# A new order of instructions for the first and the last batch of a fused transformer block

### What is the reference?

```python
def s4d_kernel(log_dt, B, inv_A_real, A_imag, x):          # state space kernel, length 1024
    dt = exp(log_dt); A = -exp(inv_A_real) + 1j * A_imag    # 128 channels, 64 states
    C = B * x * (exp(A * dt) - 1) / A
    return 2 * einsum('chn,hnl->chl', C, exp(A * dt * arange(1024))).real

def attention(x):                                           # 16 batches, 128 rows, 32 heads of 32
    q, k, v = rotary(x @ wq.T), rotary(x @ wk.T), x @ wv.T
    p = softmax(where(causal, q @ k.T * 32 ** -0.5, -1e30))
    return (p @ v) @ wo.T

def ffn(x):                                                 # int8 rows, int8 weights
    s = max(abs(x), axis=1) / 127
    q = clip(round(x / s), -127, 127)
    return (q @ qweight_t) * s * wscale + bias

h = s4d_kernel(...)                                         # (16, 128, 1024), float32
h = h + attention(layernorm(h))
h = h + ffn(layernorm(h))
```

### What does the change do?

Every engine gets a written-out order for batch 0, and the loop starts at batch 1. The last chunk's value product goes in two pieces: its first half stays ahead of batch 0's queries, its second half comes behind batch 0's first keys; both now land in the `ops` banks instead of `pj`. Scores of batch 0 stand between two pieces of a query or key product. Of the eight tiles of output weights, four are split in batch 0 and four in batch 1 (before: all in batch 0), and the first projection waits for the tile that it reads instead of for all eight. The broadcasts of `wscale` and `bias` go from wave 2 to wave 6 of batch 1. In the last batch the three remaining weightings of the batch before are together, its second output half is turned before wave 3, its maxima stand ahead of more normalisations, and the quantisation and feed-forward product of batch 13 come behind the last maximum and the last weighting. The semaphores of the output weights' second load are those of their first, with a count of 32.

```diff
+        def values_bank(n, hf):
+            return ops[:, hf].rearrange("p k t -> p (k t)") if n == LAST_ROWS else pj[:, hf]
@@ projected
-                    pe.wait_ge(out_low, NA)
+                    pe.wait_ge(out_low, max(ks) + 1)
@@ sync, batch 0 (and i == 1)
-                    if i == 0 and w < 4:
-                        load_out(W_OUT[4 + w:5 + w])
+                    if i == 1 and w < 3:
+                        load_out(W_OUT[5 + w:6 + w])
+                    if i == 1 and w == 3:
+                        load_residual(0)
...
-                    if w == 2 and i == 1:
+                    if w == 6 and i == 1:
                         sp.wait_ge(out_low, NA)
                         sp.dma_start(wsc[:], wscale...
@@ sync, last batch
+            outputs_turned(LAST - 1, 1)
+            probabilities_turned(LAST, 3)
             load_values(LAST, 1)
-            probabilities_turned(LAST, 3)
-            outputs_turned(LAST - 1, 1)
             load_residual(LAST)
-            quantised_turned(LAST - 2)
-            for w in range(4, 7):
+            for w in range(4, 6):
                 probabilities_turned(LAST, w)
             outputs_turned(LAST, 0)
-            probabilities_turned(LAST, 7)
+            for w in range(6, WAVES):
+                probabilities_turned(LAST, w)
+            quantised_turned(LAST - 2)
             outputs_turned(LAST, 1)
@@ vector, batch 0
-            for hf in range(2):
-                values_low(dve, LAST_ROWS, hf)
+            values_low(dve, LAST_ROWS, 0)
             queries_rotated(0, 0)
             keys_rotated(0, 0)
+            values_low(dve, LAST_ROWS, 1)
+            for w in range(3):
+                maxima(0, w)
             queries_rotated(0, 1)
-
-            for i in range(LAST):
+            maxima(0, 3)
+            keys_rotated(0, 1)
+            out_lows(W_OUT[0:1])
+            queries_rotated(1, 0)
+            out_lows(W_OUT[1:2])
+            normalise(0, 0)
+            for w in range(4, 6):
+                maxima(0, w)
+            keys_rotated(1, 0)
+            maxima(0, 6)
+            normalise(0, 1)
+            maxima(0, 7)
+            normalise(0, 2)
+            queries_rotated(1, 1)
+            normalise(0, 3)
+            out_lows(W_OUT[2:4])
+            normalise(0, 4)
+
+            for i in range(1, LAST):
@@ vector, last batch
-            maxima(LAST, 0)
-            normalise(LAST - 1, 5)
-            maxima(LAST, 1)
+            for w in range(2):
+                maxima(LAST, w)
             keys_rotated(LAST, 1)
             maxima(LAST, 2)
-            normalise(LAST - 1, 6)
+            for w in range(5, WAVES):
+                normalise(LAST - 1, w)
             maxima(LAST, 3)
-            normalise(LAST - 1, 7)
             residual_normed(LAST - 2)
             row_largest(LAST - 2)
-            quantise(LAST - 2)
             normalise(LAST, 0)
             maxima(LAST, 4)
             normalise(LAST, 1)
-            maxima(LAST, 5)
-            normalise(LAST, 2)
-            maxima(LAST, 6)
-            normalise(LAST, 3)
+            for w in range(5, 7):
+                maxima(LAST, w)
+            for w in range(2, 4):
+                normalise(LAST, w)
             maxima(LAST, 7)
+            quantise(LAST - 2)
             residual(LAST - 1, 0)
@@ tensor, batch 0
-            for hf in range(2):
-                values(pe, LAST_ROWS, xt, hf)
-            pe.wait_ge(v_low, 2 * LAST_ROWS + 1)
+            first, second = range(4), range(4, NA)
+            values(pe, LAST_ROWS, xt, 0)
+            pe.wait_ge(v_low, 2 * NEXT_LAST + 1)
             queries(0, 0)
-            pe.wait_ge(v_low, 2 * LAST_ROWS + 2)
+            pe.wait_ge(v_low, 2 * NEXT_LAST + 2)
             keys(0, 0)
+            values(pe, LAST_ROWS, xt, 1)
             pe.wait_ge(q_rot, 1)
-            queries(0, 1)
+            queries(0, 1, first)
             scores(0, 0)
+            queries(0, 1, second)
             pe.wait_ge(k_rot, 1)
             keys(0, 1)
-
-            for i in range(LAST):
+            pe.wait_ge(q_rot, 2)
+            queries(1, 0)
+            pe.wait_ge(v_low, 2 * NCH)
+            weigh(0, 0)
+            pe.wait_ge(k_rot, 2)
+            keys(1, 0, first)
+            scores(0, 1)
+            keys(1, 0, second)
+            weigh(0, 1)
+            pe.wait_ge(q_rot, 3)
+            queries(1, 1)
+            for w in range(2, 4):
+                weigh(0, w)
+            pe.wait_ge(k_rot, 3)
+            keys(1, 1, first)
+            weigh(0, 4)
+            keys(1, 1, second)
+
+            for i in range(1, LAST):
@@ tensor, last batch
-            for w in range(5, 7):
+            for w in range(5, WAVES):
                 weigh(LAST - 1, w)
             pe.wait_ge(k_rot, 2 * NB)
-            projected(LAST - 1, 0, first)
-            weigh(LAST - 1, 7)
-            projected(LAST - 1, 1, first)
+            for hf in range(2):
+                projected(LAST - 1, hf, first)
             scores(LAST, 1)
             for w in range(2):
                 weigh(LAST, w)
             projected(LAST - 1, 0, second)
-            for w in range(2, 4):
+            weigh(LAST, 2)
+            projected(LAST - 1, 1, second)
+            for w in range(3, 7):
                 weigh(LAST, w)
-            projected(LAST - 1, 1, second)
-            for hf in range(2):
-                weigh(LAST, 4 + hf)
-                pe.wait_ge(op_taken, 2 * (LAST - 1) + hf + 1)
-                ffn(LAST - 2, hf)
-            weigh(LAST, 6)
             pe.wait_ge(p_rdy, WAVES * LAST + 6)
             projected(LAST, 0, first)
             weigh(LAST, 7)
+            for hf in range(2):
+                pe.wait_ge(op_taken, 2 * (LAST - 1) + hf + 1)
+                ffn(LAST - 2, hf)
             projected(LAST, 1, first)
```

More of the change, by code:

```diff
@@ L249, in values_high @@
             need(act, v_stored, 32 * n)
-            act.activation(vh[:, 16 * hf:16 * hf + 16, 0:HD], pj[:, hf].rearrange("p (j d) -> p j d", d=HD), ACT.Copy,
+            act.activation(vh[:, 16 * hf:16 * hf + 16, 0:HD], values_bank(n, hf).rearrange("p (j d) -> p j d", d=HD), ACT.Copy,
                            scale=V_SHIFT / X_SCALE).then_inc(v_high, 1)
@@ L256, in values_low @@
             hh = slice(16 * hf, 16 * hf + 16)
-            dve.scalar_tensor_tensor(out=vl[:, hh], in0=pj[:, hf].rearrange("p (j d) -> p j d", d=HD), scalar=V_SHIFT / X_SCALE,
+            dve.scalar_tensor_tensor(out=vl[:, hh], in0=values_bank(n, hf).rearrange("p (j d) -> p j d", d=HD), scalar=V_SHIFT / X_SCALE,
                                      in1=vh[:, hh, 0:HD], op0=ALU.mult, op1=ALU.subtract).then_inc(v_low, 1)
@@ L274, in values @@
             need(pe, v_low, 2 * (n - 1) + hf + 1)
-            product(pe, V, hf, pj[:, hf], lambda k: turned[:, 0, k], lambda k: turned[:, 1, k], v_full)
+            product(pe, V, hf, values_bank(n, hf), lambda k: turned[:, 0, k], lambda k: turned[:, 1, k], v_full)
         xs_rows = xs[:].rearrange("p r n -> p (r n)")
@@ L320, in vit_block @@
             k_full, k_taken = sem("k_full"), sem("k_taken")
-            out_in = [sem(f"out_in{n}") for n in range(NA)]
+            out_in = w_in[O * NA:]
             params_in, ones_rdy = sem("params_in"), sem("ones_rdy")
@@ L980, in _ @@
             normed_turned(0)
+            store_values(sp, NEXT_LAST)
             for n, words in enumerate(w8_words):
                 sp.dma_start(words, w8.rearrange("(k p) n -> p k n", p=P)[:, 4 * n:4 * n + 4]).then_inc(w8_in, 16)
-            store_values(sp, NEXT_LAST)
             load_out(W_OUT[0:2])
+            queries_turned(0, 0)
+            keys_turned(0, 0)
             store_values(sp, LAST_ROWS)
-            queries_turned(0, 0)
+            normed_turned(1)
             for hf in range(2):
                 load_values(0, hf)
-            keys_turned(0, 0)
-            normed_turned(1)
+            for w in range(2):
+                probabilities_turned(0, w)
             queries_turned(0, 1)
-            load_out(W_OUT[2:4])
-            for i in range(LAST):
+            probabilities_turned(0, 2)
+            load_out(W_OUT[2:3])
+            probabilities_turned(0, 3)
+            keys_turned(0, 1)
+            normed_turned(2)
+            queries_turned(1, 0)
+            load_out(W_OUT[3:4])
+            for w in range(4, 6):
+                probabilities_turned(0, w)
+            keys_turned(1, 0)
+            for w in range(6, WAVES):
+                probabilities_turned(0, w)
+            queries_turned(1, 1)
+            load_values(1, 0)
+            load_out(W_OUT[4:5])
+            outputs_turned(0, 0)
+            for i in range(1, LAST):
                 for w in range(WAVES):
@@ L1005, in _ @@
                     if w == 2:
-                        if i:
-                            outputs_turned(i - 1, 1)
-                            load_values(i, 1)
+                        outputs_turned(i - 1, 1)
```

(127 more changed lines are left out.)

### What did one profiled run look like?

The page is one execution under the profiler, slowest core; times in us unless marked ns, Lnnn a source line. Parts: engine busy times, 40 slices in busy tenths (PEclk is TensorE's granted clock), DMA queues, the critical chain, the costliest instruction groups (busy, mean ns, idle before and its releaser), DMA issues.

```text
span 986.8 us, 18965 instructions
## 1 busy us (share of the span) xinstructions
PE 885.4 (90%) x6976; PEld 452.4 (46%) x6976; DVE 732.0 (74%) x1398; ACT 493.9 (50%) x1053; POOL 477.1 (48%) x531
## 2 busy tenths in 40 slices
PE   1639999999989959999999999999999999999675
PEld 0224655655544425444544544454445444544332
DVE  7998869986521476677787687777876877878865
ACT  6873426755521565455455554454554555555410
POOL 3182224656632334355464654654555646546541
PEclk9889999999999979999999999999999999999898
DMA  9926656566565688978988998888899879987942
GB/s 338 391 84 173 183 181 192 162 203 185 150 188 180 154 160 157 183 133 173 164 142 159 165 160 155 151 160 162 131 171 164 148 161 161 154 167 144 169 86 64
DMA packets 370458, 165.49 MB, mean 168 GB/s; under 512 B 324160, under 2 KB 352576, under 8 KB 370368
## 3 DMA queue, kind: packets, MB, share of 16 engines
q1 hardware_dynamic: 370368, 164.30, 75.4%
HBM read 50.87 MB, written 33.69 MB: 86 GB/s over the span
## 4 chain that ended last, share of the span: by engine, by line
PE 49%; DVE 8%; DMA 5%; POOL 4%; ACT 2%; SPq 2%; issue 2%; DVEq 0%; ACTq 0%
PE pj L264 40%; PE pj L1483 4%; DMA xs<-x_dram 2%; PE sc L1462 2%; DVE negmax L1191 1%; DVE sc L1189 1%; POOL wt L1061 1%; PE ops L1472 1%; ACT pr L1359 1%; PE sc L264 1%; PE ops L1474 1%; DMA wt<-wt 1%; PE ops L1473 1%; SPq L942 1%; DMA xt<-x_dram 1%
## 5 line engine op out<-in xcount | busy, mean ns | idle before, releaser
L264 PE MATMUL pj<-wt,xt 128*128 128x512 f16 x1488 | 337.9, 384 | 24.0 <-DMA xt<-xs 20.5
L1359 ACT ACTIVATE pr<-sc,negmax 128x128 f32<-128x128 f32 x512 | 146.2, 368 | 207.6 <-DVE negmax L1193 207.5
L1061 POOL TENSOR_TENSOR wt<-pr,wt 128x512 f16<-128x512 f32 x128 | 152.7, 1193 | 198.2 <-ACT wt L1363 198.2
L264 PEld LDWEIGHTS pj<-wt,xt 128*128 128x128 f16 x1488 | 142.9, 99 | 194.7 <-DMA xt<-xs 23.0
L264 PE MATMUL pj<-wt,ot 128*128 128x512 f16 x768 | 175.9, 383 | 7.9 <-DMA ot<-osp 5.1
L264 PE MATMUL pj<-wt,xs 128*128 128x512 f16 x768 | 174.2, 381 | 1.8 <-DMA xs<-x_dram 1.6
L1061 POOL TENSOR_TENSOR qs<-qr,qs 128x512 f16<-128x512 f32 x64 | 86.0, 1344 | 96.3 <-ACT qs L1352 80.6
L264 PEld LDWEIGHTS pj<-wt,ot 128*128 128x128 f16 x768 | 73.0, 98 | 92.9 <-DMA ot<-osp 5.2
L264 PEld LDWEIGHTS pj<-wt,xs 128*128 128x128 f16 x768 | 72.6, 98 | 85.5 <-issue 4.1
L1169 DVE SCALAR_TENSOR_TENSOR qr<-pj,coef,sinp 128x256 f32<-128x256 f32 x64 | 30.8, 481 | 89.9 <-ACT sinp L1340 46.9
L1191 DVE TENSOR_REDUCE negmax<-sc 128x4 f32<-128x512 f32 x128 | 88.5, 691 | 4.4
(11 more groups left out here) (170 smaller groups left out, 1369.5 us busy)
## 6 DMA issues: line engine op xcount, KB each, us to landing
kl<-k_dram SPq DMA_DIRECT2D x22, 512.0 KB, 3.3
k_dram<-kst SPq DMA_DIRECT2D x32, 256.0 KB, 3.4
x_dram<-xs SPq DMA_DIRECT2D x15, 512.0 KB, 3.6
vh_dram<-vh SPq DMA_DIRECT2D x16, 264.0 KB, 3.7
vh<-vh_dram SPq DMA_DIRECT2D x32, 132.0 KB, 2.6
wt<-in_L_attn_wv SPq DMA_DIRECT2D x8, 512.0 KB, 7.3
wt<-in_L_attn_wk SPq DMA_DIRECT2D x8, 512.0 KB, 15.1
wt<-in_L_attn_wq SPq DMA_DIRECT2D x8, 512.0 KB, 8.8
```

Source lines behind the costliest of these rows:

```text
L264: last = pe.matmul(bank, a(k), wt[:, m, k, hf, part], start=(k, n) == (0, 0), stop=(k, n) == (NA - 1, 2))
L1061: pool.tensor_tensor(out_, full, high, ALU.subtract).then_inc(done, 1)
L1359: last = act.activation(pr[:, g % 2, j], sc[:, w % 4, j], ACT.Exp, bias=negmax[:, w, j:j + 1])
```

### How long did it take before?

| | |
|---|---|
| median of three runs | 990.7 us (989.35 to 990.86) |
| profiled execution | 988.62 us, span 986.8 us |
| busy in the span: TensorE (PE) | 885.4 us, 90% |
| VectorE (DVE) | 732.0 us, 74% |
| ScalarE (ACT) | 493.9 us, 50% |
| GpSimd (POOL) | 477.1 us, 48% |
| DMA queue q1, share of 16 engines | 75.4% |

### What happened to the run time?

The edit saved 1.0% of the run time.

| | before | after |
|---|---|---|
| median | 990.8 us | 980.8 us (four runs, 980.13 to 984.21) |
| ratio | | 0.990, 95% interval 0.9882 to 0.9918 |
| profiled execution | 988.6 us, span 986.8 us | 984.2 us, span 982.4 us |

The profiled execution of after was the longest of its four, and that of before was shorter than the four behind its median, so the two spans differ by 4.4 us where the medians differ by 10.0.

A forecast was written before the change was run, and what follows sets the result against it. The prediction took TensorE as gapless in the steady batches, so only its waits and clock in the opening and close could change: 990.7 - 9 - 5 = 976.7 us, said as 977, range 968 to 987.

The forecast's parts named there:

- The time can only move in the opening and the close: Steady batches: TensorE has no gap and its work is unchanged, so only stretches around batch 0 and the last batch move.
- The opening gives back 9 of 15.5 us: Around batch 0: of 12.4 us of TensorE waits plus at most 3.1 us of clock, 9 us come back.
- the 12.4 us that the prediction counted: Opening, TensorE's waits: exponentials 2.6 us, VectorE's normalisation 3.5 us, turned probabilities 6.3 us.
- The softmax chain over the engines remains as a wait: Opening: the chain through VectorE, ScalarE, GpSimd and the turning DMA remains, so 9 of 15.5 us are expected.
- The close gives back 5 us: Around the last batch: turning an output half before wave 3 opens about 6 us; 5 us counted after late quantisation.
- the 3.4 us of the DMA alone: Close: TensorE's wait for the DMA turning the last but one batch's second output half, 3.36 us, could go.
- its slow matmuls would return to full pace: Close, behind that DMA: twelve matmuls taking 5.30 us take 2.59 at full clock, so 2.7 us are open.
- The late quantisation, the prediction's term against it: Close: quantisation and its feed-forward product slide behind the last weighting, counted against the about 6 us open.
- One in-order DMA queue is the strongest danger: Batches 0 and 1: weightings wait for one crowded queue, late quantisation delays the tail; 994 us, chance of slower 0.08.
- The broadcasts of scale and bias only move to a later wave: Opening: the broadcasts are not removed, only moved to a later wave; no separate size given.

The follow-up runs named there:

- second trace: Profile of the changed kernel run once more with no edit, span 977.8 us; measured 981.5 us, ratio 0.989 against the kernel before.

### Why was the prediction right, and where it was off?

The prediction was 977 us (968 to 987) from 990.7; measured are 980.8. The direction and the range held; the gain was 10.0 us instead of 14. The close came out as forecast, the opening did not: its gain was mis-sized, and the mechanism that was to limit it was another.

**Main cause of the measured gain.** Two gains of about 5 us each, around batch 0 and around the last batch. With the last batch's old order put back, the new kernel took 986.8 us instead of 981.5: the close is worth 5.2 us, and the opening the rest (that kernel is 6.3 us below the kernel before, run beside it; the two traces give 4.7 and 5.0 us for the opening). In the opening, up to batch 1's first scores, TensorE's idle time fell from 12.1 to 2.8 us, since its waits for turned keys (2.2 us), exponentials (2.6), a normalisation (3.5) and turned probabilities (3.9) went, and its matmuls took 4.0 us less at a granted clock of 0.98 instead of 0.90. So these scores came 13.3 us sooner after the same start; then 8.6 us were lost again inside batch 1. Which of the opening's edits (earlier scores, batch 1's products between the weightings, half of the splitting moved away) removed which wait was not tried one by one.

**"The time can only move in the opening and the close": right.** From batch 2's first scores to the last batch's first scores the traces take 503.2 us before and 504.4 and 502.3 us after. TensorE is not quite without gaps there, as the prediction said: it waited 1.8 us in some 455 us before.

**"The opening gives back 9 of 15.5 us": mis-sized.** It gave 5 to 6. One of the waits in the 12.4 us that the prediction counted (2.4 us) lies behind batch 1's first scores, and one of 2.2 us ahead of batch 0's first scores was left out; the two nearly cancel. What failed is the landing place: the prediction took the splitting of four output weight tiles, moved from batch 0 to batch 1, as time taken off VectorE, and did not price where it lands. It lands between the first four maxima of batch 1. A split has two halves: ScalarE writes the high one, and VectorE then the low one. VectorE's low half waits for ScalarE's high half, which stands in ScalarE's program behind the exponentials, which wait for the maximum just ahead on VectorE; the next maximum waits behind the low half. The engines take turns, 2 to 3 us of waiting on each side per wave, and batch 1's second scores wait 8.0 us for the fourth exponentials. That this order, not the splitting work, is the cause is shown by the kernel that put ScalarE's high half ahead of the exponentials, with the tiles loaded earlier: the same splits in the same places on VectorE, TensorE's wait down to 1.2 us, 971.6 us. The tiles' late arrival alone was small: loaded earlier without that, they left a wait of 7.7 us and 980.2 us. With all four splits behind the fourth maximum the wait went too, but the first projection then waited 4.2 us for the low halves (977.6 us). And the opposite mistake is dear: high half first with the loads left behind each wave's turned probabilities made the wait 20.8 us and the time 995.5 us. The Trainium skill, "PSUM — Partial Sum Buffer", section "Engine vs sequencer instructions", calls the queues of ScalarE, VectorE and GpSimd strict FIFO. These traces agree: with the tiles loaded earlier ScalarE waited for none of them, and still each high half ran only behind exponentials that waited for VectorE (11.8 us in four waits) while VectorE waited 8.0 us for the high halves.

**"The softmax chain over the engines remains as a wait", the reason for 9 instead of 15.5: not borne out.** No wait on exponentials remained in batch 0. The one that came, in batch 1, was made by the order of two engines and could be avoided: with the high half first and the tiles early, the opening, from chunk 14's values to batch 2's first scores, took 106.5 us instead of 121.5 before, 15.0 us less. Nearly all of the 15.5 us was open, the softmax chain being the same. That the forecast came within 4 us has some luck in it: it held back 6.5 us for a reason that did not hold, and a cost that it had not seen took 8.6.

**"The close gives back 5 us": right,** 5.2 us by putting the old order back, 2.7 and 4.2 in two traces. The step behind it held in part. The DMA that turned batch 14's second half was no longer waited for (5.1 us before, more than the 3.4 us of the DMA alone that the prediction counted; 0.5 us in the second trace of after), nor were the last batch's two turned halves (5.1 us). The forecast that its slow matmuls would return to full pace held for these twelve (5.30 to 2.60 us), but the slow stretch only moved: waits of 3.8 us for the normalisations of batch 14, put behind three maxima, and then of 3.3 us for turned probabilities came, and slow matmuls beside them (24 in 7.55 us, 12 in 5.09 us). In all, TensorE's waits behind 905 us fell only from 22.6 to 19.0 us (19.7 in the second trace); which of the new waits takes how much was not tried. The late quantisation, the prediction's term against it, cost little: the feed-forward product of batch 13 waited for nothing, and the later ones 7.9 us instead of 7.5.

**"One in-order DMA queue is the strongest danger": a small cost in the change, but real.** Batch 0's second scores stood 2.8 us. The turned keys that they need were issued behind the turning of wave 3's probabilities, some 1.8 us after the keys were ready, and landed as the scores began; that the 2.8 us come from this is read from the times and was not tried. A late weight tile cost ScalarE 1.8 to 2.2 us and VectorE 2.4 us more. Only when ScalarE's high halves went ahead of its exponentials, with the loads left in place, did the queue's order cost 14 us.

**"The broadcasts of scale and bias only move to a later wave":** no wait of 2.4 us as the one at 398 us before appears in batch 1 after. Their effect was not measured by itself.

### What carries over to other kernels?

When work is moved into another stretch of two in-order engines, write out for each engine what stands ahead of it: if A's item needs B's item, B's needs A's previous one, and each sits behind the other's next step, the two take turns even with short items (here 1.1 and 1.3 us each, and 8.0 us of waiting for a third engine). Put the producer's item ahead of the step that depends on the consumer, and make sure that its input is issued at least one round earlier: with early loads that swap took the wait from 7.7 to 1.2 us, with late ones from 8.0 to 20.8. After removing waits at one place, look at the same engine's next stretch of equal length; here the gap that had moved showed in 25 us windows.

### What did the runs show of the hardware beyond what was expected?

Waits cost more than their length. In the changed kernel the 8.0 us of idle TensorE were followed by 48 score matmuls in 1.47 us (0.85 us elsewhere) and nine projection matmuls in 3.58 us, where nine take 2.10 us elsewhere, about 2.1 us more, at a granted clock of 0.85 for the 25 us window; in the second trace it was 1.5 us more. Where the wait was 1.2 us, the same window had a clock of 1.00, and the time fell by more than the wait. The extra does not grow with the wait: behind 20.8 us of idling it was 1.3 us, and behind 4.2 us (the kernel with all splits behind the fourth maximum) 21 matmuls took 7.66 us instead of 4.69, 3.0 us more. Twelve matmuls of 512 columns take 2.60 us at full clock and up to 5.30 us, about twice as long: the clock's two levels, 2.4 and 1.2 GHz. The Trainium skill, "TensorE: Matmul & The Clock Gate", "Part 1: The HAM clock gate", names these two levels for a busy and an idle array. The factor of about 2 (2.04) between the two stretches agrees.
